# Expert weights converted earlier, clears on another queue, and one normalisation moved between engines in a four-block transformer kernel

## The diff under test

- Layer 1's output weights (`C_WOUT`) swap places with the first two experts' eight chunks. The experts' high parts are made on ScalarE before and between the queries' copies, their low parts on GpSimd between the powers of the MLP's last four blocks and right after them. The expert order begins with experts 5 and 3, whose blocks lie over the upper halves of the up and down weights.
- The four output chunks are now converted inside the attention loop, two in `k` = 0 and two in `k` = 1; of the other experts one chunk in each `k` from 2 to 13, where it was two in each `k` from 1 to 10.
- The 15 clears of `Xscr` are issued by SP instead of GpSimd.
- Layer 1's normalised rows (`norm_rows`) are made on ScalarE as x * rstd + nbias; GpSimd makes nbias by a new small instruction (`norm_bias`) after the power.
- On VectorE the mask addition of the second half (`mask_add(k, 1)`), which evicts scores from PSUM, goes in front of `rowsT_low`; at the loop's end two `slot_rows` go behind the residual work.

```diff
@@ -340,11 +342,22 @@
         C_FC = C_UP + 8
         C_DOWN = C_FC + 5
         C_WQ1 = C_DOWN + IT
-        C_WOUT = C_WQ1 + KT
-        C_EX = C_WOUT + KT
-        C_POOL = C_EX + 7 * KT
-        C_ALL = C_EX + NE * KT
-        ORDER = [6, 5, 7, 3, 2, 1, 4, 0]
+        C_EX = C_WQ1 + KT
+        N_EARLY = 2 * KT
+        C_WOUT = C_EX + N_EARLY
+        C_REST = C_WOUT + KT
+        C_ALL = C_REST + NE * KT - N_EARLY
+        C_POOL = C_ALL - KT
+        ORDER = [5, 3, 6, 7, 2, 1, 4, 0]
+
+        def late_number(c):
+            return c - C_UP + 1 if c < C_EX else c - C_UP + 1 - N_EARLY
+
+        def expert_number(c):
+            return c - C_EX if c < C_WOUT else c - C_EX - KT
+
+        def chunk_of(n):
+            return C_EX + n if n < N_EARLY else C_EX + KT + n
 
         Wq_v = Wq.rearrange("(k p) n -> k p n", p=P)
         Wo_v = Wo.rearrange("(h p) n -> h p n", p=P)
...
@@ -463,12 +476,16 @@
 
         def expert_chunk(c):
 
-            e, k = ORDER[(c - C_EX) // KT], (c - C_EX) % KT
+            e, k = ORDER[expert_number(c) // KT], expert_number(c) % KT
             return ex_v[e, k], Ex[e][:, 0, k, :], Ex[e][:, 1, k, :]
 
         def expert_block_free(eng, c):
 
-            e, k = ORDER[(c - C_EX) // KT], (c - C_EX) % KT
+            e, k = ORDER[expert_number(c) // KT], expert_number(c) % KT
+            if k == 0 and e == 5:
+                eng.wait_ge(m_up, 2 * IT)
+            if k == 0 and e == 3:
+                eng.wait_ge(m_down, B)
             if k == 0 and e == 2:
                 eng.wait_ge(s1_mm, QUADS1 // 2)
             if k == 0 and e in (1, 4):
...
@@ -484,7 +501,7 @@
         def up_bank(u):
             return bank[(2, 3, 2, 3, 0, 1, 2, 3)[u % IT]]
 
-        EX_STEPS = [(2 * max(k - 1, 0), 2 * k) for k in range(11)] + [(20, 20)] * 5 + [(20, 22), (22, 24), (24, 28)]
+        EX_STEPS = [(8, 8)] * 2 + [(6 + k, 7 + k) for k in range(2, 14)] + [(20, 20)] * 2 + [(20, 22), (22, 24), (24, 28)]
         A = slice(None)
         block = ctx.enter_context(nc.Block())
 
...
@@ -608,9 +625,16 @@
                 else:
                     load_raw(c, expert_chunk(c)[0])
 
-            for c in range(C_EX, C_ALL):
+            for c in range(C_EX, C_WOUT):
                 load_expert(c)
-                if c == C_EX + 6 * KT:
+            for c in range(C_WOUT, C_REST):
+                load_late(c)
+            sp.wait_ge(tables_made, 1)
+            for j in range(TILES):
+                sp.dma_start(Xscr[j * P:(j + 1) * P], zeros).then_inc(xscr_zero, 16)
+            for c in range(C_REST, C_ALL):
+                load_expert(c)
+                if c == chunk_of(6 * KT):
                     sp.wait_ge(o1_mm, 2 * QUADS1)
                     sp.dma_start(ebias, expert_b).then_inc(eb_loaded, 16)
 
...
@@ -728,19 +752,26 @@
                 ln_power(2 * B + b)
             for k in range(KT):
                 late_low(C_WQ1 + k)
+            pool.wait_ge(m_fc2, B)
+            pool.memset(zeros, 0.0).then_inc(tables_made, 1)
+
+            def expert_low(n):
+                c = chunk_of(n)
+                _, hi, lo = expert_chunk(c)
+                pool.wait_ge(ex_hi, n + 1)
+                pool.tensor_tensor(lo, raw[:, c % 4, :], f32(hi), ALU.subtract).then_inc(chunk_split, 1)
+
             for b in range(HALF, B):
                 z_power(b)
                 ln_power(2 * B + b)
-
-            pool.wait_ge(m_down, B)
-            pool.memset(zeros, 0.0).then_inc(tables_made, 1)
-            pool.wait_ge(tables_made, 1)
-            for j in range(TILES):
-
-                pool.dma_start(Xscr[j * P:(j + 1) * P], zeros).then_inc(xscr_zero, 16)
-                if j == TILES // 2:
-                    for k in range(KT):
-                        late_low(C_WOUT + k)
+                expert_low(b - HALF)
+            for n in range(KT, N_EARLY):
+                expert_low(n)
+
+            def norm_bias(b):
+                pool.wait_ge(ln_rstd, 3 * B + b + 1)
+                pool.tensor_scalar(nbias[:, b:b + 1], meanvar[:, b, 0:1], rstd[:, b:b + 1], -1.0, ALU.mult, ALU.mult
+                                   ).then_inc(ln_bias, 1)
 
             steps_made = [1]
 
...
@@ -749,11 +780,6 @@
                 steps_made[0] += 1
                 ins.then_inc(tables_made, 1)
                 pool.wait_ge(tables_made, steps_made[0])
-
-            def expert_low(c):
-                _, hi, lo = expert_chunk(c)
-                pool.wait_ge(ex_hi, c - C_EX + 1)
-                pool.tensor_tensor(lo, raw[:, c % 4, :], f32(hi), ALU.subtract).then_inc(chunk_split, 1)
 
             def shift1(k, half):
                 sc = heads1(scores1(k, half))
...
@@ -765,9 +791,13 @@
                 if k < QUADS1:
                     for half in range(2):
                         shift1(k, half)
+                if k < 2:
+                    late_low(C_WOUT + 2 * k)
+                    late_low(C_WOUT + 2 * k + 1)
                 first = tasks1(k)[0]
                 if first is not None:
                     ln_power(3 * B + first)
+                    norm_bias(first)
                 if k == QUADS1:
                     pool.wait_ge(o1_mm, 2 * QUADS1)
                     table_link(pool.memset(table[:, :], 1.0))
...
@@ -780,11 +810,12 @@
                     table_link(pool.iota(iota_tiles, pattern=[[1, TILES]], base=0, channel_multiplier=0,
                                          allow_small_or_imprecise_dtypes=True))
                 if k < QUADS1 + 1:
-                    for c in range(*EX_STEPS[k]):
-                        expert_low(C_EX + c)
+                    for n in range(*EX_STEPS[k]):
+                        expert_low(n)
             ln_power(4 * B - 1)
-            for c in range(C_EX + EX_STEPS[QUADS1 + 1][0], C_POOL):
-                expert_low(c)
+            norm_bias(B - 1)
+            for n in range(EX_STEPS[QUADS1 + 1][0], (NE - 1) * KT):
+                expert_low(n)
 
             pool.wait_ge(slots_made, 1)
             pool.wait_ge(xscr_zero, 16 * TILES)
...
@@ -978,23 +1009,25 @@
                 act.activation(qT1[:, half, 0, m, :], q1_bank(n), ACT.Copy, scale=SCALE1
                                ).then_inc(q1_hi, 1)
 
+            def expert_high(n):
+                c = chunk_of(n)
+                expert_block_free(act, c)
+                act.wait_ge(raw_loaded[c % 4], 16 * (c // 4 + 1))
+                act.copy(expert_chunk(c)[1], raw[:, c % 4, :]).then_inc(ex_hi, 1)
+
+            for n in range(KT):
+                expert_high(n)
             for n in range(2 * M1):
                 if n < M1:
                     ln_high(2 * B + 4 + n)
                 q1_high(n)
+                if n < M1:
+                    expert_high(KT + n)
                 if M1 - 1 <= n < 2 * M1 - 1:
                     part, a = (n - M1 + 1) // 2, (n - M1 + 1) % 2
                     act.wait_ge(par_made, 1)
                     act.wait_ge(m_down, B)
                     act.activation(KD[:, part, a, :], f32(KT1[:, part, :]), ACT.Copy, scale=par1[:, a:a + 1]).then_inc(kd_made, 1)
-            for k in range(KT):
-                late_high(C_WOUT + k)
-
-            def expert_high(c):
-                expert_block_free(act, c)
-                act.wait_ge(raw_loaded[c % 4], 16 * (c // 4 + 1))
-                act.copy(expert_chunk(c)[1], raw[:, c % 4, :]).then_inc(ex_hi, 1)
-
             def probs_copy(k, half):
                 for a in range(2):
                     act.wait_ge(p1_T, 4 * k + 2 * half + a + 1)
...
@@ -1010,6 +1043,12 @@
                 act.wait_ge(o1_T, b + 1)
                 act.copy(OT1[:, b % 2, 0], task_bank(b).rearrange("p (k t) -> p k t", k=KT)).then_inc(o1_hi, 1)
 
+            def norm_rows(b):
+                act.wait_ge(ln_bias, b + 1)
+                act.wait_ge(o1_T, b + 1)
+                act.activation(hrow[:, b % 2, :], X[:, b, :], ACT.Identity, bias=nbias[:, b:b + 1], scale=rstd[:, b:b + 1]
+                               ).then_inc(ln_row, 1)
+
             def normT_copy(b):
                 act.wait_ge(ln_T, 3 * B + b + 1)
                 act.copy(hrow[:, b % 2, :], task_bank(b)).then_inc(g1_xt, 1)
...
@@ -1020,13 +1059,19 @@
                     probs_copy(k - 1, 0)
                 if first is not None:
                     rowsT_high(first)
+                if second is not None:
+                    norm_rows(second)
                 if 1 <= k <= QUADS1:
                     probs_copy(k - 1, 1)
                 if second is not None:
                     normT_copy(second)
                 if k == QUADS1 + 1:
                     rowsT_high(B - 1)
+                if k < 2:
+                    late_high(C_WOUT + 2 * k)
+                    late_high(C_WOUT + 2 * k + 1)
                 if k == QUADS1 + 2:
+                    norm_rows(B - 1)
                     normT_copy(B - 1)
                 if k < QUADS1:
                     exp1(k, 0)
...
@@ -1035,15 +1080,15 @@
```

(40 more changed lines are left out.)

## The program it belongs to

```python
x = x + tanh(g_xattn[0]) * L0_xattn(_layernorm(x), ctx, ...)      # 32 heads of 128, 8 per KV head
x = x + tanh(g_ffn[0])   * L0_ffn(_layernorm(x), ...)            # up 512->1024, relu**2, down; latent branch; layernorm
x = x + tanh(g_xattn[1]) * L1_xattn(_layernorm(x), ctx, mask)    # 32 heads of 16, 256 keys, softmax, then @ w_out.T
x = x + tanh(g_ffn[1])   * L1_ffn(_layernorm(x), ...)            # top-1 of 8 experts, each 512 x 512
return x

def L1_ffn(xf):
    gates = softmax(xf @ gate_w.T + gate_b)
    selected = argmax(gates, axis=-1)
    for j in range(8):
        out = out + where((selected == j)[:, None], xf @ expert_w[j].T + expert_b[j], 0.0)
    return out
```

## Where the time went without the edit

| | before |
|---|---|
| median of 3 runs | 1129.68 us |
| profiled execution, its own time | 1128.78 us |
| its span | 1127.0 us |
| PE busy | 1034.0 us (92%) |
| DVE busy | 612.1 us (54%) |
| ACT busy | 507.6 us (45%) |
| POOL busy | 412.4 us (37%) |
| chain that ended last | PE 78%, DVE 7%, POOL 5%, issue 3%, ACT 3%, DMA 3% |
| PE busy, 820 to 845 us of the span (MLP and queries) | 25.00 of 25 us |
| PE busy, 860 to 880 us (the queries' end, start of layer 1's attention) | 9.57 of 20 us, granted clock 0.73 |
| PE, DVE, ACT, POOL busy, 940 to 960 us (layer 1's attention) | 16.07, 17.41, 12.94, 14.88 of 20 us |
| the same, 980 to 1000 us (no expert conversions there) | 17.78, 17.98, 13.20, 9.35 of 20 us |

### Profiler output for the unedited kernel

One profiled execution on the slowest core, in us unless ns is written; L12 is line 12 of the kernel. 1 busy time (PEld: TensorE's weight loads), 2 busy tenths in 40 slices (PEclk: granted clock), 3 DMA queues, 4 the chain that ended last, 5 costly groups with the idle time before them and its releaser, 6 DMA issues.

```text
span 1127.0 us, 15649 instructions
## 1 busy us (share of the span) xinstructions
PE 1034.0 (92%) x5820; PEld 857.9 (76%) x5820; DVE 612.1 (54%) x1059; ACT 507.6 (45%) x1180; POOL 412.4 (37%) x323
## 2 busy tenths in 40 slices
PE   7999899999999999999999999899997687885792
PEld 5788788888888888888888888678786465663581
DVE  6612355555555555555555568556575588967222
ACT  4322355555555555555555547431324677652130
POOL 2400433333333333333333226343034777635103
PEclk9999999999999999999999999999999899995696
DMA  9737422222222222222222223220013312102445
GB/s 306 229 108 208 152 84 87 90 97 92 86 85 85 84 85 84 84 85 84 87 92 96 92 75 122 65 57 1 1 38 113 103 58 59 37 2 94 159 149 177
DMA packets 85083, 109.63 MB, mean 97 GB/s; under 512 B 8265, under 2 KB 42825, under 8 KB 85009
## 3 DMA queue, kind: packets, MB, share of 16 engines
q1 hardware_dynamic: 82528, 100.50, 28.3%
q0 software_dynamic: 2480, 8.13, 2.1%
HBM read 79.76 MB, written 28.84 MB: 96 GB/s over the span
## 4 chain that ended last, share of the span: by engine, by line
PE 78%; DVE 7%; POOL 5%; issue 3%; ACT 3%; DMA 3%; SPq 0%; POOLq 0%; DVEq 0%; ACTq 0%
PE PS L410 24%; PE PS L411 23%; PE PS L412 23%; PE PS L1595 4%; POOL work L761 2%; PE PS L1769 1%; DVE max L1358 1%; DVE stats L1084 1%; PE PS L1490 1%; POOL arena L756 1%; POOL arena L676 1%; POOL Xscr L793 1%; PE PS L1887 1%; DMA Kscr<-arena 1%; POOL work L800 1%
## 5 line engine op out<-in xcount | busy, mean ns | idle before, releaser
L410 PE MATMUL PS<-arena 128*128 128x512 f32 (+2 forms) x1076 | 401.0, 373 | 15.1 <-DVE arena L1078 7.3
L412 PE MATMUL PS<-arena 128*128 128x512 f32 (+2 forms) x1076 | 395.2, 367 | 0.0
L411 PE MATMUL PS<-arena 128*128 128x512 f32 (+2 forms) x1060 | 389.4, 367 | 0.0
L410 PEld LDWEIGHTS PS<-arena 128*128 128x128 f32 x1076 | 205.1, 191 | 55.9 <-issue 10.9
L699 POOL TENSOR_TENSOR work<-work,rinv 128x1024 f32<-128x1024 f32 x64 | 121.3, 1895 | 337.3 <-DVE rinv L1180 337.3
L412 PEld LDWEIGHTS PS<-arena 128*128 128x128 f32 x1076 | 204.9, 190 | 33.7
L411 PEld LDWEIGHTS PS<-arena 128*128 128x128 f32 x1060 | 202.4, 191 | 30.2
L883 ACT ACTIVATE work<-PS,nmax 128x256 f32<-128x256 f32 x256 | 119.2, 471 | 68.3 <-DVE nmax L1164 68.3
L1164 DVE TENSOR_REDUCE nmax<-PS 128x2 f32<-128x512 f32 x128 | 87.7, 687 | 77.6 <-PE PS L412 77.6
L876 ACT CAST arena_end<-PS 128x512 fp32r<-128x512 f32 x64 | 37.5, 586 | 176.3 <-PE PS L412 176.3
L410 PE MATMUL PS<-arena,arena_end 128*128 128x512 f32 x264 | 108.6, 411 | 2.2 <-DVE arena_end L1173 1.5
(11 more groups left out here) (156 smaller groups left out, 1265.7 us busy)
## 6 DMA issues: line engine op xcount, KB each, us to landing
arena<-Kscr SPq DMA_DIRECT2D x64, 256.0 KB, 3.0
arena<-Vscr SPq DMA_DIRECT2D x64, 256.0 KB, 2.6
raw<-in_Wq SPq DMA_DIRECT2D x32, 256.0 KB, 3.5
Kscr<-arena SPq DMA_DIRECT2D x32, 256.0 KB, 2.8
Vscr<-arena SPq DMA_DIRECT2D x32, 256.0 KB, 2.9
raw<-in_Wo SPq DMA_DIRECT2D x32, 256.0 KB, 3.5
raw<-in_expertT SPq DMA_DIRECT2D x32, 256.0 KB, 2.6
Xscr<-arena_end POOLq DMA_DIRECT2D x15, 256.0 KB, 3.8
```

Of the source, the lines that this page charges most:

```text
L410: pe.matmul(acc, w[0], m[0], start=first, stop=False)
L411: pe.matmul(acc, w[0], m[1], start=False, stop=False)
L412: return pe.matmul(acc, w[1], m[0], start=False, stop=last)
```

## Forecast, written ahead of the run

The prediction took VectorE as the fullest engine and its chain through GpSimd's shift as the loop's limit, with TensorE bounding a pair near 14.4 us. It summed 3 + 9 + 1 + 1.3 = 14.3 us, so 1115.4 us, range 1107 to 1123 us.

## On the chip

Change in run time: -1.0%.

| | before | after |
|---|---|---|
| median | 1129.15 us (4 runs, 1128.45 to 1131.35) | 1117.7 us (4 runs, 1114.94 to 1118.72) |
| ratio | | 0.9897, 95% interval 0.9881 to 0.9913 |
| span of the profiled execution (its own time) | 1127.0 us (1128.78) | 1117.0 us (1118.72) |
| DVE, ACT, POOL busy | 612.1, 507.6, 412.4 us | 608.1, 512.5, 405.7 us |

The account below looks back on a forecast made before the run.

Parts of the forecast that it names:

- The premise: Up to the queries' end PE is busy all the time, so added work should ride in other engines' idle time.
- The start: Start of layer 1's attention: without low parts and clears GpSimd's first shift comes 4 us earlier, output chunks leaving 3 us.
- The loop: Layer 1's attention loop: less VectorE work and fewer conversions per k save 1.8 us in each of five pairs, 9 us.
- the two later ones: Later in layer 1's attention loop, beyond the five pairs: 1 us gained, though conversions now go there too.
- the idle 1.62 us: VectorE's wait before the low part in each loop pair: the mask addition fills it; part of 1.8 us per pair.
- halving the conversions in each `k`: In the attention loop: half the conversions per k also lighten GpSimd and ScalarE; no separate size given.
- The loop's end: The tail: the last normalised rows (1.41 us) and two rows before them leave VectorE's chain, a gain of 1.3 us.

Follow-up runs that it names:

- dense conversions: Changed kernel with the loop's twelve expert chunks converted two in each k from 2 to 5, the last four at k = 10 and 11; 1121.68 us, ratio 0.9915.

## Afterwards

### Why the prediction was right, and where its terms were wrong

Forecast were 1115.4 us and a gain of 14.3 us, as a sum of four terms: 3 us at the start of layer 1's attention, 9 us and 1 us in its loop, and 1.3 us at its end. Measured were 1117.7 us, a gain of about 11.5 us. The two profiled executions lie 10.1 us apart; between the queries and the end the gain is 10.6 us. The direction and the range were right; the terms missed in both directions, and that the misses partly cancelled was luck.

The premise that conversions added ahead of the queries ride in idle time held: from layer 0's attention to the queries' end the two traces took 195.83 and 195.79 us.

**Main cause.** The gain has two parts. First, the output weights no longer stand between the queries and GpSimd's first shift. They are written over the queries' operand, so before the change GpSimd waited 13.43 us for ScalarE's first copy of them, spent 4.95 us on their low parts and 3.7 us on clears. The blocks that the early experts' weights go to were free already. The first shift moved from 8.53 to 2.62 us behind the queries, 5.9 us, and every kernel with the conversions moved shows these 2.6 us, while the kernel with only the moves around VectorE kept 8.53 us. Second, the normalised rows left VectorE: with conversions moved and the old mask order, six pairs of `k` took 101.78 us with the rows on VectorE and 95.73 us with them on ScalarE. In the full change 97.48 us remained of 102.70, since the new mask order took 1.75 us back.

**The start was undersized.** The prediction counted 4 us and took 1 us off for output chunks now converted in `k` = 0. The shift came 5.9 us earlier, and the stretch from the first shift to the first residual sum shortened too, by 1.1 us, in spite of those chunks: they took the place of others, and six chunks are converted in that stretch in both traces. Both of the named causes, the low parts and the clears, were taken to hold the shift; with the clears alone put back on GpSimd, ahead of the wait, all 15 went out in 8.27 us of idle time and the first shift stayed 2.62 us behind the queries. So moving the weights was enough. In the old order seven clears stood behind the weights' low parts and took the last 3.7 us ahead of the shift; what moving only the clears would have given there was not run.

**The loop was oversized.** The prediction gave 1.8 us to each of five pairs and 1 us to the two later ones. Pairs full of conversions did fall by 1.65 us (17.86 to 16.21), but the pair of 15.98 us, which had none, became 16.21 us. The six pairs from the first residual sum on gained 5.2 us; the loop's first `k` are in the 1.1 us named above. Two steps of the reasoning failed:

- That filling the idle 1.62 us ahead of the low part with the mask addition is gain. In the new loop most of the wait was gone without it: with the addition put back behind the low part that part waited 0.64 to 0.80 us, and a pair took 16.04 us. In the changed kernel, at 16.21 us, the chain ran through the addition (1.2 us) into the low part, and the residual sum waited 1.05 us for TensorE instead of 0.58. In the new order the small comparison behind the low part took 0.96 us instead of 0.22, beside a shift of GpSimd's; how much of the 0.17 us is due to it was not isolated.
- That halving the conversions in each `k` is gain over the whole loop. It spread them, 14 chunks in four of the six pairs before and 10 in five after: without the moves around VectorE, conversions and clears alone shortened the fullest pairs from 17.86 to 16.94 us and lengthened the empty one from 15.98 to 17.25 us, and over six pairs 0.92 us was left. With the rows on VectorE the number of chunks does show in the first five pairs: 17.3 to 17.9 us with four chunks, 16.8 to 17.3 us with two, 15.98 us with none. With the rows on ScalarE and the conversions moved it hardly does: 16.7 us with four, 16.2 us with two or none.

The moves without the conversions gave only 2.83 us over the six pairs, and the kernel took 1128.91 us, where the one before took 1130.36 us beside it. Both halves together gave 5.22 us, more than 0.92 + 2.83. What makes them add up to more was not isolated; it is not the number of chunks alone, since pairs with four took up to 17.25 us in the kernel with only the moves and 16.7 us in the changed kernel with dense conversions.

**The loop's end had the wrong sign.** The prediction took 1.41 us of normalised rows and two rows ahead of them as a gain of 1.3 us. Measured was a loss of 2.8 us: 10.41 to 12.87 us between the last two residual sums and 14.77 to 15.09 us from there to the ranks. Three things stand against the move there. Behind a residual sum the way goes over GpSimd's power, as before, and now also over GpSimd's bias and ScalarE, and nothing else is left to overlap it with. This is the end of the seventh block after the change, the chain in order of time:

```profile
998.91 0.76 DVE X L1425
999.70 0.71 DVE stats L1129
1000.88 0.56 POOL rstd L681
1001.83 0.82 ACT hrow L1049
1002.79 1.09 PE PS L1523 x4
```

From the sum to TensorE's transposes are 3.88 us, where the trace before had 3.41 us (1010.56 to 1013.97 us): 0.47 of the 2.46 us. And the seven slot rows, now in one piece, ran into GpSimd's conversions: 8.09 us after, 1.95 + 3.32 us before, with 1.48 us of normalised rows between; the stage grew by 0.32 us. With the last two blocks' rows back on VectorE and two slot rows back ahead of the last of them the two stages took 1.93 us less. The granted clock was lower too: it was 0.50, the lower level of 1.2 GHz, through the last output product after the change, and partly 1.00, the level of 2.4 GHz, before it. Two windows of the kernel after, then of the kernel before; columns are the stretch, its length, busy us of PE, PEld, DVE, ACT and POOL, granted clock, DMA share and GB/s:

```profile
1004.00:1008.00 4.00, 4.00 (x16) 3.48 (x15) 0.69 (x1) 2.12 (x4) 2.01 (x2) 0.50 0.46 120
1008.00:1012.00 4.00, 3.75 (x9) 2.35 (x8) 0.22 (x1) 0.00 (x0) 0.00 (x0) 0.50 0.04 15
```

```profile
1012.00:1016.00 4.00, 2.24 (x19) 1.79 (x17) 1.94 (x7) 2.14 (x5) 3.10 (x7) 1.00 0.00 0
1016.00:1020.00 4.00, 3.90 (x13) 3.13 (x13) 0.44 (x1) 0.75 (x2) 1.36 (x2) 0.57 0.39 135
```

That product with its residual wait took 5.35 us after (1006.43 to 1011.78) and 4.48 us before (1016.49 to 1020.97), and the four transposes ahead of it 1.09 us against 0.64. So 1.3 of the 2.46 us are TensorE's at a lower clock; no run held the clock and changed only the way, and how much of its fall the move brought stays open.

The loop was forecast about 5 us and its end 4 us too high; the start, whose gain of 5.9 + 1.1 us was 4 us larger than its term, covered part of that, and 1.2 us came from the stage behind the ranks, which varies by 2.3 us over kernels with the same code. So the total came out within the range.

### What to carry to other kernels

When an engine in order stands in front of a stage, look for work in its program whose destination is still being read, and swap it with work whose destination is free: here this came with a gain of 5.9 us, and with it done the clears that had looked equally guilty cost nothing where they were. Take work off the fullest engine where the loop overlaps it, but leave it where the pipeline drains: a way over three engines that is hidden in the loop is bare at its end. And an idle wait on the fullest engine is not a gain to be filled before it is known that the wait sets the loop; ask what the instruction moved in front of it now delays, and what the instructions behind it now run beside.

### What the runs showed of the hardware

An instruction of VectorE that reads one SBUF tensor can be held until the instruction that GpSimd is in has ended. The normalised rows (128 x 512) took 0.54 us with GpSimd idle. Where they began during one of its subtractions they took 0.75 to 1.48 us, and ended 0.28 or 0.29 us behind that subtraction: in the trace before, 1.40 us, at 947.95 against 947.67 us; with the rows on VectorE and one conversion at a time, 0.98 us, at 941.57 against 941.28 us. So what counts is the time left of the running subtraction, not how many follow. GpSimd paid too: in that trace before, its next subtraction took 1.46 us instead of 1.27. The comparison (128 x 8), 0.22 us otherwise, took 0.65 to 1.70 us where it began 0.6 to 1.7 us ahead of the end of a shift, and ended within 0.04 us of that end every time.

In the last stage of the loop seven slot rows took 8.09 us, 1.16 us each, while GpSimd ended one pair of conversions and did four more in 5.67 us:

```profile
1015.83 8.09 DVE L1384 TENSOR_SCALAR work<-X,meanvar,rstd 128x512 f32<-128x512 f32 x7
...
1017.96 5.67 POOL L762 TENSOR_TENSOR arena<-raw,arena 128x512 fp32r<-128x512 f32 x4 [0.85 <-ACT arena L1016]
```

The maxima (L1403, 1.20 to 1.22 us) had one duration throughout, in the same loop. The Trainium skill, page "SBUF — State Buffer", section "Who interferes with whom", states that GpSimd and a VectorE `tensor_scalar` in a two-port mode take one shared pair of ports for a whole instruction each, while `tensor_reduce` never contends on this chip; by that rule the traces agree, with 0.54 against 1.40 us for the one and 1.20 us for the other. The same section says that TensorE and ScalarE never wait for that pair; ScalarE's form of the rows took 0.81 to 0.83 us in all eight blocks, beside conversions or not, which agrees. No view shows which mode VectorE was in. So the move paid for more than the 0.54 us of work it took off VectorE: it took a collision away, and the new place of the mask addition brought another one in.
